# Moving the gate projection from the projection stage into the recurrence of a gated delta-rule layer

### What is the reference?

```python
# x: (8, 2048, 1024) f32, H = 16 heads of 64
def attn(x):                       # x is already layer-normed
    q, k, v, gate = x @ Wq.T, x @ Wk.T, x @ Wv.T, x @ Wg.T
    beta  = sigmoid(x @ Wb.T)
    alpha = exp(-exp(A_log) * softplus(x @ Wa.T + dt_bias))
    q = q / norm(q) / 8;  k = k / norm(k)          # per head
    # per token, S is 64 x 64 per head
    S = S * alpha
    delta = (v_t - k_t @ S) * beta_t
    S = S + outer(k_t, delta)
    y_t = q_t @ S
    ctx = rmsnorm(y, norm_w) * silu(gate)
    return ctx @ Wo.T + bo
x = x + layernorm(attn(layernorm(x)))
x = x + layernorm(ffn(layernorm(x)))   # ffn: FP6-like rounding in blocks of 32, then one 1024 x 1024 product
```

### Which lines change?

The gate projection, its Silu and its product with norm_w leave stage 1. The turned input is stored instead (st_x) and loaded per pair in stage 2 (lt), where 16 gate matmuls run in slots 0 to 4; ScalarE makes the Silu in slots 4 and 5, with a table load called up in slot 3 and the Ln table called back in slot 5, and four DMAs put the gate into the layout of the heads. norm_w is applied as a scale of the ct copy. The close keeps k2, qk and utk as 128 rows of 512 (even heads of a pair in rows 0 to 63, odd ones in 64 to 127), so it has 4 turns of 128x128 for 8, and its evictions are 128x256 for 64x512; the values of the next window are computed inside it. The fillers go from 19 a pair to 10, and the dense matmuls are divided anew over slots and parts. The GpSimd DMA scratch is set to 8192.

```diff
-    nc = bass.Bass("TRN2", target_bir_lowering=False)
+    nc = bass.Bass("TRN2", target_bir_lowering=False, dynamic_dma_scratch_size=8192)
...
-    PPK = ["al", "k0", "k1", "q0", "q1", "v0", "v1", "pt", "b0", "b1", "g0", "g1"]
+    PPK = ["al", "k0", "k1", "q0", "q1", "v0", "v1", "pt", "b0", "b1"]
...
+        def place_gate(p):
+            e.wait_ge(*at("gs", (p, 1)))
+            if p >= 1:
+                e.wait_ge(*at("ctx", p - 1))
             for w2 in range(2):
                 for h2 in range(2):
-                    dst = s_lg[h2 * 64:(h2 + 1) * 64, b * D + w2 * 512:b * D + (w2 + 1) * 512]
-                    src = d_g[p, w2 * 64:(w2 + 1) * 64, :].rearrange("t (h g e) -> t g h e", g=2, e=DH)
+                    dst = s_lg[h2 * 64:(h2 + 1) * 64, w2 * 512:(w2 + 1) * 512]
+                    src = s_gs[w2 * 64:(w2 + 1) * 64, :].rearrange("t (h g e) -> t g h e", g=2, e=DH)
...
+                e.wait_ge(*at("tb", (i, "x")))
+                e.dma_start(out=d_xt[i], in_=s_xt[:, (i % 2) * D:(i % 2 + 1) * D]
+                            ).then_inc(*tick("st_x", i, 16))
...
-            e.wait_ge(*pp_at(i, "g1"))
-            e.tensor_tensor(hd(s_g[:]), hd(s_g[:]), s_nw[:].unsqueeze(1).broadcast_to((128, H, DH)),
-                            ALU.mult).then_inc(*tick("gn", i))
...
-                for oh in range(2):
-                    project(i, "b", oh)
-                project(i, "g", 0)
+                project(i, "b", 0)
                 if i + 1 < NPAIR:
                     e.wait_ge(*at("xn", i + 1))
                     turn8(s_xn, (i + 1, "x"))
-                project(i, "g", 1)
+                project(i, "b", 1)
...
+        WARM = {5: 1, 9: 1, 10: 1, 11: 3, 12: 2, 13: 1, 14: 1}
...
-            if slot not in (4, 11):
-
-                for n in range(2 - c % 2):
-                    e.matmul(P_SU[:], s_idb[:], s_wo[:, n * 512:(n + 1) * 512], start=True, stop=True,
-                             skip_group_check=True)
+            for n in range(WARM.get(slot, 0) if q >= 2 or slot != 11 else 0):
+                e.matmul((P_PO[0] if slot == 11 else P_SU)[:], s_idb[:], s_wo[:, n * 512:(n + 1) * 512],
+                         start=True, stop=True, skip_group_check=True)
...
-                for n in range(4):
-                    mm = e.transpose(bank[0:64, n * 128:(n + 1) * 128],
-                                     s_uh[:, b * 512 + (rnd * 4 + n) * 64:b * 512 + (rnd * 4 + n + 1) * 64],
-                                     s_idf[:])
+                for n in range(2):
+                    o = b * 512 + (rnd * 2 + n) * 128
+                    mm = e.transpose(bank[:, n * 128:(n + 1) * 128], s_uh[:, o:o + 128], s_idf[:])
                 mm.then_inc(*tick("ut%d" % rnd, w))
+            if w + 1 < NW:
+                values(w + 1)
...
+                if r == 0:
+                    mm.then_inc(*tick("yh", w))
+                    e.wait_ge(*at("yh", w))
             mm.then_inc(*tick("yq", w))
...
+        GATE = (((0, 0), (0, 0), (0, 1)), ((1, 2), (2, 4), (4, 5)), ((5, 6), (6, 8), (8, 9)),
+                ((9, 10), (10, 11), (11, 12)), ((12, 13), (13, 14), (14, 16)))
...
+                if slot < 5:
+                    gate(q, *GATE[slot][part])
...
-                e.copy(s_ct[:].rearrange("p (f w t) -> p w f t", f=NP, w=2),
-                       as_bf(P_SU).rearrange("p (w f t) -> p w f t", f=NP, w=2)).then_inc(*tick("cte", q - 1))
+                e.activation(out=s_ct[:].rearrange("p (f w t) -> p w f t", f=NP, w=2),
+                             in_=as_bf(P_SU).rearrange("p (w f t) -> p w f t", f=NP, w=2), func=AF.Copy,
+                             scale=s_nw[:]).then_inc(*tick("cte", q - 1))
...
+                if slot == 3:
+
+                    e.activation(out=s_sm[:, 216:217], in_=s_eps[:, 0:1], func=AF.Silu)
+                if slot in (4, 5):
+                    oh = slot - 4
+                    if q > 0 and oh == 0:
+                        e.wait_ge(*at("ctx", q - 1))
+                    e.wait_ge(*at("gf", (q, oh)))
+                    e.activation(out=s_gs[:, oh * 512:(oh + 1) * 512], in_=P_PO[oh][:], func=AF.Silu
+                                 ).then_inc(*tick("gs", (q, oh)))
+                if slot == 5:
+
+                    e.activation(out=s_sm[:, 216:217], in_=s_eps[:, 0:1], func=AF.Ln)
...
-                    e.copy(s_utk[r0:r0 + 64, 0:512], P_UT[0:64, :]).then_inc(*tick("utk0", w))
+                    e.copy(s_utk[:, 0:256], P_UT[:, 0:256]).then_inc(*tick("utk0", w))
```

More of the change, by code:

```diff
@@ L168, in build_program @@
     s_wf = sbuf("wf_", (128, NP * D), BF16)
+    s_wg = sbuf("wg_", (128, NP * D), BF16)
+    s_nw = sbuf("nw", (128, 1), F32)
     s_b3 = sbuf("b3_", (35, D), BF16)
@@ L173, in build_program @@
     ph0 = []
-    s_w = {m: sbuf("w_" + m, (128, NP * D), BF16, ph0) for m in "kqvbg"}
+    s_w = {m: sbuf("w_" + m, (128, NP * D), BF16, ph0) for m in "kqvb"}
     s_wa = sbuf("wa_", (128, NP * H), BF16, ph0)
@@ L239, in build_program @@
     s_pd3 = sbuf("pd3", (128, 1792), F32, ph1)
-    s_lk2 = sbuf("lk2", (128, 2 * D), F32, ph1)
-    s_lqk = sbuf("lqk", (128, 2 * D), F32, ph1)
-    s_lg = sbuf("lg", (128, 2 * D), BF16, ph1)
+    s_bd = sbuf("bd", (128, 4 * 2 * NP * 56), F32, ph1)
+    s_u = sbuf("u_", (128, 2 * 64), F32, ph1)
+    s_p1 = sbuf("p1_", (128, 128), F32, ph1)
+    s_utc = sbuf("utc", (128, 2 * 128), F32, ph1)
+    s_p2 = sbuf("p2_", (128, 256), F32, ph1)
+    s_lk2 = sbuf("lk2", (128, 2 * 512), F32, ph1)
+    s_lqk = sbuf("lqk", (128, 2 * 512), F32, ph1)
+    s_lt = sbuf("lt", (128, 2 * D), BF16, ph1)
     s_xr = sbuf("xr", (128, 2 * D), F32, ph1)
     s_uh = sbuf("uh", (128, 2 * 512), F32, ph1)
-    s_utk = sbuf("utk", (128, D), F32, ph1)
+    s_utk = sbuf("utk", (128, 512), F32, ph1)
     s_sgm = sbuf("sgm", (128, 512), F32, ph1)
-    s_p2 = sbuf("p2_", (128, 256), F32, ph1)
+    s_ct = sbuf("ct", (128, D), BF16, ph1)
     s_ya = sbuf("ya", (128, D), F32, ph1)
+    s_lg = sbuf("lg", (128, D), BF16, ph1)
     s_yb = sbuf("yb", (128, D), F32, ph1)
@@ L404, in store, with by_rows @@
                         ).then_inc(*tick("outs", p, 16))
+        def by_rows(scr, w):
+            return bass.AP(scr.tensor, w * 128 * 512, [[512, 64], [64 * 512, 2], [1, 512]])
         def blocks(j):
@@ L473, in sync @@
                 e.dma_start(out=d_a[j], in_=s_am[:]).then_inc(*tick("st_a", j, 16))
-                e.dma_start(out=d_qk[j], in_=s_qm[:]).then_inc(*tick("st_qk", j, 16))
+                for w2 in range(2):
+                    e.dma_start(out=by_rows(d_qk, 2 * j + w2),
+                                in_=s_qm[w2 * 64:(w2 + 1) * 64, :].rearrange("p (r x) -> p r x", r=2)
+                                ).then_inc(*tick("st_qk", j, 16))
             if i == NPAIR:
@@ L486, in sync @@
                 e.wait_ge(*at("k2", i))
-                e.dma_start(out=d_k2[i], in_=s_k2[:]).then_inc(*tick("st_k2", i, 16))
-                e.wait_ge(*at("gn", i))
-                e.dma_start(out=d_g[i], in_=s_g[:]).then_inc(*tick("st_g", i, 16))
+                for w2 in range(2):
+                    e.dma_start(out=by_rows(d_k2, 2 * i + w2),
+                                in_=s_k2[w2 * 64:(w2 + 1) * 64, :].rearrange("p (r x) -> p r x", r=2)
+                                ).then_inc(*tick("st_k2", i, 16))
             if i > 0 and i != NPAIR - 1:
                 blocks(j)
-        for name in ("st_v", "st_g", "st_k2", "st_kt", "st_qt", "st_be", "st_qk", "st_a"):
+        for name in ("st_v", "st_x", "st_k2", "st_kt", "st_qt", "st_be", "st_qk", "st_a"):
             e.wait_ge(*at(name, NPAIR - 1))
@@ L510, in sync @@
             q = w // 2
+            if w >= 1 and w + 1 < NW:
+                e.wait_ge(*at("yq", w - 1))
+                load_state(w + 1)
             if w + 2 < NW:
@@ L526, in sync @@
             if w % 2 == 0:
+                place_gate(q)
                 if w + 2 < NW:
@@ L577, in gpsimd @@
                 e.wait_ge(*at("st_k2", i - 1))
-            e.tensor_tensor(hd(s_k2[:]), hd(s_kh[:]), bh(s_ptx[:, 16:32]), ALU.mult
-                            ).then_inc(*tick("k2", i))
+            for r in range(2):
+                kh, pt = (x.rearrange("p (m r x) -> p m r x", m=4, r=2)[:, :, r] for x in (
+                    s_kh[:], s_ptx[:, 16:32]))
+                k2 = e.tensor_tensor(s_k2[:, r * 512:(r + 1) * 512].rearrange("p (m g d) -> p m g d", m=4, g=2),
+                                     kh.rearrange("p m (g d) -> p m g d", g=2),
+                                     pt.unsqueeze(3).broadcast_to((128, 4, 2, DH)), ALU.mult)
+            k2.then_inc(*tick("k2", i))
             e.wait_ge(*pp_at(i, "q1"))
@@ L858, in tensor @@
         e.wait_ge(*at("tb", (NPAIR - 1, "b")))
-        for k in ("b1", "g0", "g1"):
-            e.wait_ge(*pp_at(NPAIR - 1, k))
+        e.wait_ge(*pp_at(NPAIR - 1, "b1"))
         e.wait_ge(*at("r4", (NPAIR - 1, "q", 1)))
@@ L882, in remembered @@
             e.wait_ge(*at("vin", w))
```

(114 more changed lines are left out.)

105 lines of the change are left out of this document (50 added, 55 removed), and 6 rows, old and new, of the table SEMS.

### What did one profiled run look like?

How to read it: one execution, slowest core, us unless ns; L and a number is a source line. 1 busy time by engine, 2 the same in 40 slices (tenths; PEclk the granted TensorE clock), 3 DMA queues, 4 the chain that set the end, 5 groups by cost and what they waited for, 6 DMA issues and landing times.

```text
span 1564.8 us, 33078 instructions; the slowest of 8 cores (1544.8 to 1564.8 us)
## 1 busy us (share of the span) xinstructions
PE 1169.5 (75%) x10096; PEld 618.4 (40%) x10096; DVE 933.1 (60%) x2404; ACT 838.4 (54%) x2307; POOL 988.8 (63%) x881
## 2 busy tenths in 40 slices
PE   0569888888898627578788787878878878888862
PEld 0234444444444314335344444444434434444420
DVE  1335776776554314446767767767776776776752
ACT  0146556656656413345666665665655666566532
POOL 6103446546232344857888888898898798888522
PEclk9789999999999855575987897797887788789776
DMA  9945445444435497956566856766676576575000
GB/s 154 176 92 183 144 141 177 146 145 159 138 118 178 111 201 158 186 123 144 124 148 141 187 125 160 173 150 152 146 170 140 137 183 152 145 178 118 28 27 27
DMA packets 184692, 222.34 MB, mean 142 GB/s; under 512 B 86819, under 2 KB 107587, under 8 KB 184522
## 3 DMA queue, kind: packets, MB, share of 16 engines
q1 hardware_dynamic: 176570, 207.61, 53.7%
q0 software_dynamic: 7952, 12.62, 5.3%
HBM read 168.49 MB, written 63.96 MB: 149 GB/s over the span
## 4 chain that ended last, share of the span: by engine, by line
PE 45%; DVE 21%; issue 10%; ACT 7%; SPq 6%; POOL 5%; DMA 4%; another core or an unknown queue 1%; DVEq 0%; POOLq 0%; ACTq 0%
PE bank L743 11%; PE bank L1006 7%; PE bank L925 6%; PE bank L948 3%; DMA w_v<-Wv 3%; DVE p_ L1584 3%; DVE p_ L1574 3%; PE bank L978 2%; PE bank L888 2%; PE bank L915 2%; DVE bank L1580 2%; DVE p_ L1578 2%; PE bank L904 2%; DVE cx L1630 2%; SPq L362 2%
## 5 line engine op out<-in xcount | busy, mean ns | idle before, releaser
L925 PE MATMUL bank<-bd,utc 64*64 64x64 f32 (+3 forms) x1280 | 155.6, 324 | 83.7 <-ACT utc L1220 54.6
L1574 DVE TENSOR_TENSOR p_<-tx_,bank 128x128 f32<-128x128 f32 x256 | 72.0, 281 | 237.9 <-PE bank L925 171.8
L1244 ACT ACTIVATE bd<-ad,hm 128x96 f32<-128x96 f32 (+1 forms) x512 | 184.1, 419 | 43.3 <-DMA sqk<-qm_ 31.2
L575 POOL TENSOR_TENSOR kd_<-kh_,gneg_ 128x1024 f32<-128x1024 bf16 x16 | 30.4, 1902 | 245.8 <-PE bank L769 192.3
L925 PEld LDWEIGHTS bank<-bd,utc 128*64 128x64 f32 (+1 forms) x1280 | 85.2, 165 | 188.5 <-issue 186.8
L1220 ACT COPY utc<-bank 64x128 f32<-64x128 f32 x224 | 58.0, 259 | 188.7 <-PE bank L915 188.4
L671 POOL TENSOR_TENSOR pd<-are,tx_ 128x512 f32<-128x512 f32 (+2 forms) x96 | 156.4, 1629 | 0.0
L915 PE MATMUL bank<-idf,u_ 128*64 128x128 f32 x224 | 75.0, 335 | 102.9 <-DVE u_ L1587 91.0
L948 PE MATMUL bank<-wo_,idb 128*128 128x512 bf16 x304 | 124.7, 476 | 0.0
L1230 ACT COPY u_<-bank 128x32 f32<-128x32 f32 x224 | 41.8, 187 | 151.4 <-DVE p_ L1584 146.0
L677 POOL TENSOR_TENSOR tx_<-tx_,pd 128x256 f32<-128x256 f32 x96 | 102.1, 1064 | 13.8
(11 more groups left out here) (195 smaller groups left out, 3081.1 us busy)
## 6 DMA issues: line engine op xcount, KB each, us to landing
are<-sdc SPq DMA_DIRECT2D x64, 1024.0 KB, 14.3
x_<-x SPq DMA_DIRECT2D x16, 512.0 KB, 7.2
sk<-k_ SPq DMA_DIRECT2D x16, 512.0 KB, 7.0
skt<-kt_ SPq DMA_DIRECT2D x16, 512.0 KB, 2.8
sqt<-qt_ SPq DMA_DIRECT2D x16, 512.0 KB, 3.6
sa<-am_ SPq DMA_DIRECT2D x16, 512.0 KB, 4.0
sqk<-qm_ SPq DMA_DIRECT2D x16, 512.0 KB, 5.8
lkt<-skt SPq DMA_DIRECT2D x32, 256.0 KB, 15.1
```

Source lines behind the costliest of these rows:

```text
L925: mm = e.matmul(r[h2 * 64:(h2 + 1) * 64, :, lo * 8:hi * 8], s_utc[0:k1, u0 + h2 * 64:u0 + (h2 + 1) * 64], bd[:, h2, :, (lo - 1) * 8:(hi - ...
L1244: block = e.activation(out=bd[:, :, hp], in_=ad, func=AF.Copy, scale=s_hm[:, hp:hp + 1])
L1574: first = e.tensor_tensor(p1, sq4(t3, 0), row4(r3[:, :, 0:4]), ALU.mult)
```

### How long did it take before?

| what | value |
|---|---|
| time, median of 3 runs | 1558.65 us (1556.86 to 1561.22) |
| profiled execution, span of its slowest core | 1564.8 us |
| busy share of the span: PE, DVE, ACT, POOL | 75%, 60%, 54%, 63% |
| PE busy in 300 to 400 us (stage 1), granted clock | 85.9 of 100 us, 1.00 |
| PE busy in 540 to 580 us (between the stages), DMA share | 5.5 of 40 us, 0.98 |
| PE busy in 800 to 1000 us (stage 2), granted clock | 160.5 of 200 us, 0.85 |
| ACT busy in 800 to 1000 us | 122.8 of 200 us |
| a block of stage 1 that quantises weights (first k projection at 253.17, next at 282.55) | 29.4 us |
| a block that doesn't (first q projection at 482.62, next at 510.54) | 27.9 us |
| a pair of windows (first solve at 1049.20, two windows on at 1105.35) | 56.2 us |
| filler matmuls L948, x304 | 124.7 us busy |
| Silu table load on ACT | 1.28 us |
| POOL g_ x nw, L588 x16 | 41.8 us busy, 2612 ns each |
| VectorE fq_ L1417 at 274.84, under POOL L588 (272.37 to 275.60) | 0.80 us |
| ACT idle before chunk 6's half (1069.81) | 0.94 us |

### What did the forecast say?

Stage 1 was taken as paced by GpSimd and VectorE in weight blocks, by TensorE and the input hand-over in others; the recurrence had TensorE 80% busy. Gains of 46 us and 3 us gave 1510 us, range 1478 to 1540.

### Faster or slower?

New time over old: 1.0049, so close to no change.

The changed kernel takes 1565.3 us (median of 20 runs) against 1558.9 us for the kernel before on the same chip: ratio 1.0049, 95% interval 1.003 to 1.0068. The prediction was 1510 us. The change made the kernel 0.3% to 0.7% slower. Medians are over all runs; the ratios leave out slow runs, in which the cores of one die had a lower clock.

The account below looks back on a forecast made before the run.

Parts of the forecast that it names:

- The blocks of stage 1 that quantise no weights: Stage 1: without the gate the input is turned after 8 projections, starting about 3.6 us earlier; some 7 blocks, 25 us.
- 493.84 with its terms of 2.5, 0.5 and 0.91: Stage 1: end of the qd turn, plus normalised input, a turn and a spread, said to end near 499.0.
- Block 0: Start of stage 1: it waits for the gate's weights; the next block could begin near 82 for 98.03, 16 us.
- The blocks that also quantise weights: Stage 1: paced by GpSimd and VectorE, period 29.4 us, no gate work on the chain; gain about 0.6 each, 5 us.
- the VectorE step named: Weight blocks of stage 1: a step of 0.80 us lying under the gate's GpSimd product, source of their gain.
- Stage 1 in sum: Stage 1: the gains of 25, 5 and 16 us, together 46 us, all on the path.
- The hand-over to stage 2: Between stage 1 and the recurrence: it hangs on the last block's stores, so the 46 us count on the path.
- The close: Recurrence: loses its values, half of its turns and half of the eviction; 0.8 us less, 1.6 a pair.
- Tables on ScalarE: Recurrence: two Silus of 0.6 and two loads of 1.28 us a pair overrun idle time before chunk 6 by about 1.
- The prediction's rival: Recurrence: all 3.8 us a pair of ScalarE work land on the chain, time about 1575 us; chance of slower 0.07.
- the net filler: Recurrence, TensorE: 16 gate matmuls for 9 fillers fewer, a net 7 at about 0.35 us each.
- Gate matmuls on TensorE: Recurrence: of the net 7 matmuls at about 0.35 us half may show, costing 1.2 us a pair.

### Why was the prediction wrong?

The time was forecast at 1510 us, range 1478 to 1540; it came at 1565.3 us for 1558.9 before. Stage 1 was read mostly right. The miss lies in what the gate costs in stage 2, the recurrence, where the tokens run as 32 windows, two to a pair; a pair has 16 slots, one for each chunk of 8 tokens. The main cause is ScalarE's function tables, which the gate's Silu needs changed twice a pair: with both table calls taken out of the changed kernel and a copy of the same length in place of the Silu, all gate matmuls kept, it took 1536.1 us and a ratio of 0.983 to the kernel before, where the changed kernel stands at 1.0049. Windows 2 to 30 took 37.3 us less.

Of the 55 us between forecast and time, stage 1 makes 12 (46 forecast, 33.8 measured), the first two windows of stage 2 10, windows 2 to 30 about 24 (3 us less forecast, 21.6 more measured) and the tail 2; some 6 us are a difference between the medians that the profiles don't place.

**The blocks of stage 1 that quantise no weights, 3.6 us less each: held, nearly.** Their period went from 27.9 to 24.5 us, to 25.7 in two of them, 22 us in all for the 25 forecast, since the next input no longer stands behind 24 projections and a Silu with its table load. The working behind the 3.6 doesn't add up: 493.84 with its terms of 2.5, 0.5 and 0.91 is 497.8 and not 499.0, which would have given 4.9; that the 3.6 came near is in part luck.

**Block 0, which no longer waits for the gate's weights, 16 us less: held.** The time from its al product to that of the next block went from 54.9 to 39.8 us, 15.1 less. In that execution block 0 also began 3.0 us earlier, which no term of the forecast foresaw; in the other kernels measured, all built on the changed one, it began 0.5 to 2.1 us earlier.

**The blocks that also quantise weights, 0.6 us less each: failed, in sign.** The argument was that GpSimd and VectorE pace them and the gate isn't on that chain. No gate work was on it, and the VectorE step named did fall from 0.80 to 0.19 us. But the gate's matmuls had kept TensorE at work. Without them it stands idle 3.35 us, for 0.35, ahead of the second q projection, which is on the chain; the granted clock is at the lower level there, 1.2 of 2.4 GHz, and eight matmuls take 3.3 us for 1.9. The period rose from 29.5 to 30.4 us. Twelve matmuls of 128x512 without use, added ahead of the blocks' first q projection, brought it to 28.9 us, the 0.6 less that was forecast, and took 0.8% off the changed kernel. GpSimd's product k2, which the change had put into two instructions, isn't the cause: as one instruction again it left the period at 30.2 us. The Trainium skill, in TensorE: Matmul & The Clock Gate, section "What's actually happening", says that a clock gate follows how busy TensorE has recently been; by that rule an idle engine goes to 1.2 GHz. The trace agrees, with 3.3 us for 1.9 behind the 3.35 us of rest.

**Stage 1 in sum, 46 us less: 33.8 came.** Most of the difference is the weight blocks, six periods of 0.9 us more where 5 us less were forecast. In the kernel that had the twelve matmuls together with two changes in stage 2, the first solve of window 0 came 40.1 us earlier than before the change.

**The hand-over to stage 2: a step left out.** The prediction put the start of the recurrence on the last block's stores, and didn't ask when the new input, the turned x, is loaded. Its load is issued behind those stores, and TensorE stood 22.8 us for it. Window 0 went from 29.6 to 48.5 us; window 1 went from 37.7 to 29.0, so 10.2 of the 18.9 us stayed. With that load issued ahead of those stores the kernel took 1551.8 us, 1.1% less, and the two windows 30.6 and 29.2 us.

**The close (a window's last chunk), 0.8 us less: the right mechanism, too large.** At the full clock it fell from 5.73 to 5.29 us. Of turns, values and eviction the gain was there, but ScalarE's eight scaled copies of the old state, which had lain beside the eviction, now end last.

**Tables on ScalarE, about 1 us a pair: too small, the term that decides.** The forecast took the 3.8 us of ScalarE work a pair, set the idle time ahead of chunk 6 against it and left 1 us. A table load was judged by the idle time that an engine has, not by what stands right behind it in its order: a copy of 0.17 us that TensorE's next turn waits for. Each of the two loads holds that turn up by 0.8 to 1.2 us. Without them a pair takes 55.6 us for 58.1, 2.6 us less in all, and the time fell by 2.2%, some 34 us. The prediction's rival named this, with the whole 3.8 us on the chain and 1575 us; its price for ScalarE was too high, its mechanism was the one that came. By the forecast's own terms its sum is about 1567 us (1558.65, 46 less, 61 more, 26 less for the closes, 19 more for the net filler), not 1575. The Trainium skill, in ScalarE: Activation LUTs, section "What ACT_TABLE_LOAD costs", gives 1283 ns for the load and some 1380 ns more for a drain. The trace agrees with the first (1.28 us) and not with the second: the next instruction on ScalarE begins 1.30 us after the load does.

**A third wait of the same kind wasn't foreseen.** The end of the output projection was moved to the last part of slot 10, and ScalarE, which evicts it at the end of that slot, waits 1.6 us there with the half copy of the next chunk behind it: slot 11 went from 2.9 to 4.0 us. With the projection ended in the first part of slot 10, as before the change, slot 11 was 2.9 us, but slot 10 rose from 3.7 to 5.1, with 82% of it at the lower clock, and the kernel took 1581.2 us. As it stands, that edit is no remedy; whether it would be one at the full clock no run shows.

**Gate matmuls on TensorE, 1.2 us a pair more: not seen as a loss.** With all of them in place and no table loads the pair is 1.0 us faster than before the change, about what the two closes give. Nor did taking out fillers cost clock: the mean granted clock rose from 0.839 to 0.857.

With the tables and the Silu left out, the first load issued early and the idle time of the weight blocks filled, all at once, the kernel took 1502.8 us, ratio 0.9646, which is 4.0% for the 4.1% of the three alone. This shows what the three losses cost. It is no time that the change could have had, since the gate needs its Silu and so the tables.

### What carries over to other kernels?

Work moved to an engine that has idle time is judged by what stands right behind it in that engine's order: 1.3 us of table load ahead of a 0.17 us copy on the chain cost about 1.3 us each time (2.6 us a pair, two loads), on an engine that was 65% busy. When an engine is relieved, ask what it did to its own clock: TensorE gave back 1.4 us a block behind 3.35 us of rest. And a new input of a later stage needs its place in the DMA program's order, not only data that is ready: the turned x was in DRAM for most of stage 1 and held TensorE up for 22.8 us.

### What did the runs show of the hardware that was not expected?

- Twelve extra matmuls of 128x512 (2.75 us) shortened a block by 1.5 us: the granted clock stayed at 2.4 GHz, and the second eight of the q projection behind them took 1.89 us for 3.3.
- After a table load of 1.28 us ScalarE's next instruction began 1.30 us from the load's start.
- One GpSimd product over 128x1024 took 1.90 us, and two over 128x512 took 2.05 us together.
- With the last three matmuls of a projection all put into the first part of their chunk, in place of one in each part, and no work added, the mean granted clock was 0.835 for 0.857 and the time 0.9% higher.
- The Silu of a 128x512 tile and a copy in its place took the same 0.58 us on ScalarE.
